# GNN edge stage: selection matrices built on GpSimd beside each gather, deeper message and selection rings, three banks of sums, windows in steps of 64

## The edit

For each tile, GpSimd makes that tile's selection with one `tensor_scalar` right behind its gather; VectorE's `tensor_tensor` over four tiles goes, with the iota's copy in bank 7. `select` has six places in place of two, `msg` four in place of two, the banks of sums are three in place of two. QUAD is 64 in place of 32, so there are fewer windows, and a window is added to `acc` in one or two pieces in place of one to three. TensorE sums half a group later in its order, and VectorE adds a finished window a half group later.

```diff
-QUAD = 32
+QUAD = 64
+RING, SELECTS = 4, 6
...
-        msg = sb("msg", [P, 2, HALF, 8, MUL])
+        msg = sb("msg", [P, RING, HALF, 8, MUL])
-        select = sb("select", [P, 2, HALF, P])
+        select = sb("select", [P, SELECTS, HALF, P])
-        mlp_bank, weight_bank, scaled_bank, acc_bank = banks[0], banks[1:3], banks[3:5], banks[5:7]
-        slot_bank = banks[7][:, 0:P].rearrange("p (j n) -> p j n", j=1)
+        mlp_bank, weight_bank, scaled_bank, acc_bank = banks[0], banks[1:3], banks[3:5], banks[5:8]
...
 # gpsimd, behind the gather of each tile
+                            if j == 0 and hg >= SELECTS:
+                                pool.wait_ge(e_half, hg - SELECTS + 1)
+                            pool.tensor_scalar(select[:, hg % SELECTS, j, :], iota[:], rel[:, tile:tile + 1], None,
+                                               ALU.is_equal).then_inc(e_sel, 1)
...
 # tensor, sum_receivers
-                        pe.wait_ge(e_sel, hg + 1)
+                        pe.wait_ge(e_sel, HALF * (hg + 1))
-                            if tile in FIRST and i >= 2:
-                                pe.wait_ge(e_acc, i - 1)
-                            last = pe.matmul(acc_bank[i % 2][:, 0:MSG], select[:, hg % 2, j, :],
+                            if tile in FIRST and i >= 3:
+                                pe.wait_ge(e_acc, i - 2)
+                            last = pe.matmul(acc_bank[i % 3][:, 0:MSG], select[:, hg % SELECTS, j, :],
...
                         mlp1(g + 2)
                         mlp3(2 * g + 2)
-                        sum_receivers(2 * g)
+                        sum_receivers(2 * g - 1)
                         mlp2(g + 2)
                         mlp3(2 * g + 3)
-                        sum_receivers(2 * g + 1)
+                        sum_receivers(2 * g)
+                    sum_receivers(NHALF - 1)
...
 # vector
-                    def selections(hg):
-                        dve.tensor_tensor(select[:, hg % 2], slot_bank.to_broadcast([P, HALF, P]),
-                                          rel[:, hg * HALF:(hg + 1) * HALF].rearrange("p (j n) -> p j n", n=1)
-                                          .to_broadcast([P, HALF, P]), ALU.is_equal).then_inc(e_sel, 1)
...
                     def messages(hg):
+                        if hg >= RING:
+                            dve.wait_ge(e_half, hg - RING + 1)
...
-                        pieces = {0: [(0, P, 0)], 32: [(32, 64, 0), (64, P, 0), (0, 32, 1)],
-                                  64: [(64, P, 0), (0, 64, 1)], 96: [(96, P, 0), (0, 64, 1), (64, 96, 1)]}[turn]
+                        pieces = {0: [(0, P, 0)], 64: [(64, P, 0), (0, 64, 1)]}[turn]
...
                         messages(hg)
-                        selections(hg + 1)
-                        while done < NWIN and WINDOWS[done][-1] < hg * HALF:
+                        while done < NWIN and WINDOWS[done][-1] < (hg - 1) * HALF:
                             add_window(done)
                             done += 1
```

More of the change, by code:

```diff
@@ L627, in build @@
         sender = sb("sender", [P, 4, HALF, P])
-        msg = sb("msg", [P, 2, HALF, 8, MUL])
+        msg = sb("msg", [P, RING, HALF, 8, MUL])
         side = sb("side", [P, 2, HALF, 3, MUL])
-        select = sb("select", [P, 2, HALF, P])
+        select = sb("select", [P, SELECTS, HALF, P])
         wrap = sb("wrap", [P, EDGE_TILES])
-        e_rel, e_turn = sem("e_rel"), sem("e_turn")
+        e_turn = sem("e_turn")
         e_feats = [sem("e_feats0"), sem("e_feats1")]
@@ L638, in build @@
         e_side, e_free, e_next = (sem(n) for n in ("e_side", "e_free", "e_next"))
-        e_sems = [e_rel, e_turn, *e_feats, *e_gather, e_p1, e_h1, e_p2, e_h2, e_w, e_scaled,
+        e_sems = [e_turn, *e_feats, *e_gather, e_p1, e_h1, e_p2, e_h2, e_w, e_scaled,
                   e_sel, e_msg, e_half, e_acc, e_side, e_free, e_next]
-        mlp_bank, weight_bank, scaled_bank, acc_bank = banks[0], banks[1:3], banks[3:5], banks[5:7]
-        slot_bank = banks[7][:, 0:P].rearrange("p (j n) -> p j n", j=1)
+        mlp_bank, weight_bank, scaled_bank, acc_bank = banks[0], banks[1:3], banks[3:5], banks[5:8]
         rounds = nc.values_load(rounds_word[0:1, 0:1], min_val=1, max_val=ROUNDS)
@@ L701, in sum_receivers @@
                     def sum_receivers(hg):
-                        pe.wait_ge(e_sel, hg + 1)
+                        if hg < 0:
+                            return
+                        pe.wait_ge(e_sel, HALF * (hg + 1))
                         pe.wait_ge(e_msg, hg + 1)
@@ L706, in sum_receivers @@
                             i = WINDOW_OF[tile]
-                            if tile in FIRST and i >= 2:
-                                pe.wait_ge(e_acc, i - 1)
-                            last = pe.matmul(acc_bank[i % 2][:, 0:MSG], select[:, hg % 2, j, :],
-                                             msg[:, hg % 2, j].rearrange("p k u -> p (k u)"),
+                            if tile in FIRST and i >= 3:
+                                pe.wait_ge(e_acc, i - 2)
+                            last = pe.matmul(acc_bank[i % 3][:, 0:MSG], select[:, hg % SELECTS, j, :],
+                                             msg[:, hg % RING, j].rearrange("p k u -> p (k u)"),
                                              start=(tile in FIRST), stop=(tile in LAST))
@@ L770, in _ @@
                 def _(dve):
-                    dve.tensor_copy(slot_bank[:, 0], iota[:]).then_inc(e_rel, 1)
-                    dve.wait_ge(e_rel, 1)
-                    def selections(hg):
[L775 to L778, removed]
-                        dve.tensor_tensor(select[:, hg % 2], slot_bank.to_broadcast([P, HALF, P]),
-                                          rel[:, hg * HALF:(hg + 1) * HALF].rearrange("p (j n) -> p j n", n=1)
-                                          .to_broadcast([P, HALF, P]), ALU.is_equal).then_inc(e_sel, 1)
                     def products(pair):
@@ L785, in products @@
                         tiles = slice(2 * i, 2 * i + 2)
-                        m, along = msg[:, hg % 2, tiles], side[:, hg % 2, tiles]
+                        m, along = msg[:, hg % RING, tiles], side[:, hg % 2, tiles]
                         row = sender[:, hg % 4, tiles].rearrange("p j (k u) -> p j k u", k=4)
@@ L800, in messages @@
                         dve.wait_ge(e_side, 2 * hg + 2)
-                        dve.tensor_reduce(msg[:, hg % 2, :, 7, :], side[:, hg % 2].rearrange("p j k u -> p j u k"),
+                        dve.tensor_reduce(msg[:, hg % RING, :, 7, :], side[:, hg % 2].rearrange("p j k u -> p j u k"),
                                           mybir.AxisListType.X, ALU.add).then_inc(e_msg, 1)
@@ L809, in add_window @@
                             dve.wait_ge(e_acc, i)
-                        pieces = {0: [(0, P, 0)], 32: [(32, 64, 0), (64, P, 0), (0, 32, 1)],
-                                  64: [(64, P, 0), (0, 64, 1)], 96: [(96, P, 0), (0, 64, 1), (64, 96, 1)]}[turn]
+                        pieces = {0: [(0, P, 0)], 64: [(64, P, 0), (0, 64, 1)]}[turn]
                         for low, high, after in pieces:
                             here = acc[low:high, block + after, :]
-                            last = dve.tensor_tensor(here, here, acc_bank[i % 2][low:high, 0:MSG], ALU.add)
+                            last = dve.tensor_tensor(here, here, acc_bank[i % 3][low:high, 0:MSG], ALU.add)
                         last.then_inc(e_acc, 1)
-                    selections(0)
                     done = 0
```

## What the kernel has to compute

```python
s, v = up-projected node features            # 32 scalars and 32 x 3 vectors for each node
h = silu(edge_feats @ A1 + b1)
h = silu(h @ A2 + b2)
w0, w1, w2, w3 = split(h @ A3, 4)
ss, vs = s[sender], v[sender]
out_s0 = ss * y_s * w0
out_s3 = einsum('eui,ei->eu', vs, y_v) / R3 * w3
out_v1 = ss[:, :, None] * y_v[:, None, :] * w1[:, :, None]
out_v2 = vs * y_s[:, :, None] * w2[:, :, None]
message = segment_sum(concat(out_s0, out_s3, out_v1, out_v2), receiver, num_nodes) / 10
```

## The kernel as it stood

| | |
|---|---|
| median of 3 runs | 2268.37 us |
| profiled execution, own time | 2269.83 us |
| its span in the profile | 2268.0 us |
| mean granted TensorE clock | 0.961 |
| busy over the whole span: PE, DVE, ACT, POOL | 1955.5, 1677.5, 1537.1, 1585.5 us |
| busy in the 200 us from 1600 to 1800: PE, DVE, ACT, POOL | 169.35, 152.79, 159.56, 151.15 us |
| gathers in those 200 us | 161 |

### Its profile

The page is one execution under the profiler, slowest core; times in us unless marked ns, Lnnn a source line. Parts: engine busy times, 40 slices in busy tenths (PEclk is TensorE's granted clock), DMA queues, the critical chain, the costliest instruction groups (busy, mean ns, idle before and its releaser), DMA issues. The chain is left out here.

```text
span 2268.0 us, 33130 instructions
## 1 busy us (share of the span) xinstructions
PE 1955.5 (86%) x10250; PEld 1496.2 (66%) x10250; DVE 1677.5 (74%) x3806; ACT 1537.1 (68%) x4753; POOL 1585.5 (70%) x1672
## 2 busy tenths in 40 slices
PE   6589999999999999999879888888888888888876
PEld 5477778777777777787656555555655555555555
DVE  5467777777777777777748877777777777777767
ACT  3566666666666666666558877887787877877862
POOL 0777777777777777777437777777777777777750
PEclk9799999999999999999979999999999999999989
DMA  8777777777777777777322222222222222222111
GB/s 326 228 219 239 235 240 210 211 210 211 210 211 210 211 210 211 211 209 211 91 85 57 58 53 59 58 54 58 58 58 53 58 58 53 59 58 54 53 44 57
DMA packets 121052, 309.62 MB, mean 137 GB/s; under 512 B 29058, under 2 KB 42604, under 8 KB 120876
## 3 DMA queue, kind: packets, MB, share of 16 engines
q0 software_dynamic: 93264, 273.00, 42.4%
q1 hardware_dynamic: 27612, 34.51, 4.5%
HBM read 288.14 MB, written 19.26 MB: 136 GB/s over the span
## 5 line engine op out<-in xcount | busy, mean ns | idle before, releaser
L367 POOL DMA_INDIRECT shared<-gates,seq_index x833 | 788.9, 947 | 307.0 <-issue 252.0
L662 POOL DMA_INDIRECT sender<-table,src_index x832 | 785.6, 944 | 292.6 <-issue 286.7
L754 ACT ACTIVATE bank<-bank,attr 128x64 f32<-128x64 f32 x3328 | 698.4, 341 | 16.7 <-DVE msg L793 14.7
L443 ACT ACTIVATE bank<-bank,bias 128x512 f32<-128x512 f32 (+1 forms) x663 | 417.3, 634 | 369.7 <-PE bank L402 328.0
L709 PE MATMUL bank<-msg,select 128*128 128x256 f32 x1664 | 460.4, 415 | 154.1 <-DVE msg L801 75.7
L390 PE MATMUL bank<-ident,shared 128*128 128x128 f32 x3332 | 454.9, 280 | 96.2 <-DMA shared<-gates,seq_index 77.4
L390 PEld LDWEIGHTS bank<-ident,shared 128*128 128x128 f32 x3332 | 390.1, 143 | 185.4 <-DMA shared<-gates,seq_index 115.1
L709 PEld LDWEIGHTS bank<-msg,select 128*128 128x128 f32 x1664 | 307.2, 199 | 253.9 <-issue 139.7
L402 PE MATMUL bank<-h_hi,w_lo 128*128 128x512 f32 (+1 forms) x832 | 353.0, 424 | 0.0
L790 DVE TENSOR_TENSOR side<-sender,bank 128x192 f32<-128x192 f32 x416 | 145.4, 350 | 253.5 <-DMA sender<-table,src_index 171.9
L402 PE MATMUL bank<-h_hi,w_hi 128*128 128x512 f32 (+1 forms) x832 | 321.8, 387 | 0.0
(11 more groups left out here) (88 smaller groups left out, 2032.2 us busy)
## 6 DMA issues: line engine op xcount, KB each, us to landing
shared<-gates,seq_index POOLq DMA_INDIRECT x833, 3.7
sender<-table,src_index POOLq DMA_INDIRECT x832
gates<-shared SPq DMA_DIRECT2D x49, 256.0 KB, 4.0
feats<-attr_in SPq DMA_DIRECT2D x13, 256.0 KB, 2.7
x<-x_nodes_in SPq DMA_DIRECT2D x12, 256.0 KB, 3.9
table<-up SPq DMA_DIRECT2D x12, 256.0 KB, 2.3
out<-x SPq DMA_DIRECT2D x12, 256.0 KB
shared<-x_t_in SPq DMA_DIRECT2D x3, 704.0 KB, 9.4
```

What stands on the lines that cost most here:

```text
L367: pool.indirect_dma_start(out=rows[:, k % SLOTS, j, :], out_offset=None, in_=t["gates"], in_offset=bass.IndirectOffsetOnAxis(ap=seq_index[ ...
L443: act_e.activation(candidate[:, k % 2, 0:width] if gate == 2 else values, values, ACT.Tanh if gate == 2 else ACT.Sigmoid, bias=bias2[:, ga ...
L662: pool.indirect_dma_start(out=sender[:, hg % 4, j, :], out_offset=None, in_=t["table"], in_offset=bass.IndirectOffsetOnAxis(ap=src_index[: ...
L754: last = act_e.activation(wy[:, j, :, k, :], w[:, 2 * i + j, :, min(k, 1), :], ACT.Copy, scale=attr[:, k, tile:tile + 1])
```

## A guess before measuring

The prediction took GpSimd's stream of gathers to bound the edge stage: 2268 us before, plus 208 us for 832 comparisons, minus 5 us of vanished waits, gave 2471 us, with a range from 2350 to 2570 us.

## On the chip

New time over old: 1.2246, so slower.

The changed kernel takes 2778.63 us (median of 8 runs, 2777.44 to 2779.82) against 2269.21 us before (8 runs, 2266.13 to 2270.31): a ratio of 1.2246, with an interval of 1.2233 to 1.2259. That is 509.4 us more, and above the predicted range. The span of the profiled execution is 2774.1 us.

A forecast was written before the change was run, and what follows sets the result against it.

The forecast's parts named there:

- The edge stage is bound by GpSimd's stream of gathers: Edge stage: 832 gathers, one every 1.25 us, set the pace; GpSimd waited for VectorE's messages only 5.9 us in all.
- None of that brings a gather forward: Edge stage: relieving VectorE (some 141 us of selections) and TensorE gains nothing except the 5.9 us of waits for messages.
- I estimate 0.25 us: GpSimd, between two gathers: each added 128x128 f32 comparison takes 0.25 us, 832 x 0.25 = 208 us more.
- with the 0.30 us between gathers kept as it is: GpSimd, ahead of each next gather: the 0.30 us of idle time stays unchanged when the comparison is added.
- The way to the other side: GpSimd: comparison fits inside the 0.30 us pause, step stays 1.25 us, about 2263 us; chance of faster by over 0.2%: 0.11.

## Afterwards

### Why the direction was right and the size was wrong

The prediction was 2471 us with a range from 2350 to 2570 us; the kernel takes 2778.63 us. The main cause of the outcome is the comparison that GpSimd now makes between two gathers. It lengthens the step from one gather to the next from 1.25 to 1.86 us, 831 times, which is 509 us. With the selection back on VectorE, and therefore two banks of sums, the kernel took 2268.11 us, ratio 0.9997 (0.9987 to 1.0007) to the kernel before.

- **"The edge stage is bound by GpSimd's stream of gathers": right.** GpSimd waited 5.9 us for others before and not measurably after, and every variant's time follows its step between gathers, from start to start: 1.34 us gave 2338 us (a memset in the comparison's place), 1.44 us gave 2427 us (a copy), 1.70 us gave 2644 us (half the columns), 1.79 us gave 2717 us (a comparison with a constant), 1.83 us gave 2751 us (four gathers, then four comparisons), 1.86 us gave 2779 us. In each of them 831 times the growth of the step is the growth of the time within 3 us.
- **Work taken off VectorE and TensorE does not shorten the step ("None of that brings a gather forward"): right.** With the rings, the windows of 64 and the later sums kept and the selection on VectorE, VectorE's busy time in 200 us fell from 152.79 to 127.80 us, and the time stayed at 2268.11 us. The third bank of sums is not in that kernel; with it, and a memset in the comparison's place, the time was no longer than the step between gathers explains (2338 us at 1.34 us).
- **"I estimate 0.25 us" for the comparison: the step that failed.** It was the term of the sum that was mis-sized: 0.25 us against a measured 0.628 us, and against 0.61 us net in each step. The estimate took a memset's 0.206 us and added a little for reading. Reading is indeed cheap: a copy of the same tile took 0.297 us and added 0.19 us to each step, 155 us in all. But a comparison with a constant took 0.562 us and the per-partition operand a further 0.066 us. Whether the 0.265 us between the copy and the constant comparison are a fixed charge of `tensor_scalar` or its work on each column stays open, as the copy was run at one width only. Nearest in shape was not nearest in kind: a memset says nothing of what `tensor_scalar` costs on this engine. The trace of the kernel before had no row of one, and the range should have reached to a multiple of the memset and not to 0.36 us.
- **"with the 0.30 us between gathers kept as it is": wrong, and small.** The pause ahead of a gather fell from 0.30 to 0.17 us once another instruction stood before it, which let a memset of 0.22 us cost only 0.08 us. With the comparison the gather itself grew from 0.944 to 1.028 us, which took most of that back.
- **The way to the other side, the comparison inside the 0.30 us pause:** it did not happen. With a memset in the comparison's place the pause shrank by 0.13 us, and the comparison is almost five times as long.

The Trainium skill (GPSIMD Engine Reference, 4.1 Engine selection) advises VectorE for elementwise work on a tile, and calls GpSimd about half as fast for two inputs and roughly at line rate for one. The advice agrees with these runs. The sizes differ, and the measurement decides: for this comparison, with one tile and one value for each partition as its inputs, GpSimd took 0.628 us for one tile, where VectorE took 0.678 us for four in one two-input `tensor_tensor`, which is 3.7 times as long for each tile. The two instructions differ in kind and in width, and no run made the comparison tile by tile on VectorE.

### What to carry to other kernels

Before work moves to an engine because its busy share is low, look at its step: GpSimd was 76% busy and had next to no free time, since each gather held it for 0.94 us plus a pause of 0.30 us, of which a memset could use 0.13 us. Price what moves there by an instruction of the same kind on the same engine. A memset, a copy and a comparison of the same 128x128 f32 tile took 0.22, 0.30 and 0.63 us, and lengthened the step by 0.08, 0.19 and 0.61 us; where no such row exists, the range has to show it.

### What the runs showed of the hardware

- A GpSimd `tensor_scalar` that compares with a value for each partition took 0.469 us at 64 columns and 0.628 us at 128, which is 2.5 ns a column. On a straight line through these two widths, 0.31 us beside them would be a fixed charge, about half of the longer one.
- An indirect gather of 128 rows held GpSimd for 0.94 us and was followed by a pause of 0.30 us, so gathers alone came every 1.25 us.
- A gather right behind a `tensor_scalar` takes 1.03 us in place of 0.94 us; behind a copy 0.97 us, behind a memset 0.95 us. The pause ahead of it is 0.17 us in all three cases, and 0.30 us behind another gather.
- TensorE's mean granted clock, between 1200 and 2150 us, was lower in the kernels with the longer step: 0.97 and 0.99 at 1.25 us, 0.93 at 1.34 us, 0.89 at 1.44 us, 0.85 at 1.70 us, 0.80 at 1.79 us, 0.79 at 1.86 us. In the same stretch TensorE's busy share fell from 84% before to 72% after. The clock did not set the time, since GpSimd, which did, waited for nobody.
